# Weights of queries and keys fetched during the first attention, half of their cross products mirrored, and token transposes in four banks instead of two

## The chip, the cores and the metric

One core of a Trainium2 chip runs the whole program. The metric is the time of the device for one execution, in microseconds (us); smaller is better. The engines are TensorE (PE in the profile, its weight loads PEld), VectorE (DVE), ScalarE (ACT), GpSimd (POOL) and SyncE (SP, which here only issues DMAs). Each engine runs its own instructions in program order and waits on semaphores for the others.

## The reference

Two transformer blocks follow each other on `x`, four batches of 512 tokens with 256 features. What matters here lies between the two attentions:

```
x = x + ga * L0_attn(h)                        # decay attention, ends with rms norm, gate, out projection
h = layernorm(x) * (1 + cb) + sb
x = x + gb * L0_ffn(h)
# L0_ffn: x_norm = layer_norm(h); thought = x_norm[:, -1] @ agg_w + agg_b      (one row a batch)
#         4 times: thought += gelu(layer_norm(thought) @ d1_w + d1_b) @ d2_w + d2_b
#         out = h + sigmoid(h @ gate_w + gate_b) * (thought @ bc_w + bc_b); layer_norm(out) * gamma + beta
h = layernorm(x) * (1 + ca) + sa               # input of the second attention
q = rmsnorm(h @ wq.T + bq) ;  k = rmsnorm(h @ wk.T + bk)      # mean of squares over all 2048 columns
```

The means of squares of `q` and `k` are needed before the first head of the second attention. The kernel gets them from the 256x256 matrices `G = sum over heads of w.T @ w` (one for queries, one for keys), the cross term `c = sum of w.T @ bias` and the sum of squared biases: `|h w + b|^2 = h G h + 2 c h + |b|^2`. `G` is symmetric.

## The kernel before, in words

`build` runs blocks one after the other; at the end of a block all engines meet, and each phase of it that had taken semaphores (`sems`) clears them and adds one more meeting of all engines. Blocks: the start (inputs, modulation, first normalisation); `decay_attention` (16 pairs of heads x 4 batches, 64 units u, software-pipelined); the **residual block**; `middle`; `shifted_attention` (16 heads x 4 batches); the last two blocks.

**Loads.** `load_inputs` issues, behind what the start needs, the 13 DMAs of the feed-forward weights (`ffn0`). The weights of queries and keys (`wqk`, 2 DMAs of 2056 KB, with a bias column, 257 columns a head) are issued at the start of the residual block by `load_query_key_weights`.

**Unit of the decay attention.** In step u, GpSimd runs `split_y(u-1)` (the low half `yl` of the attention output), `sum_squares(u-1)` and `decays(u+1)`; TensorE's `project_out(u-1)` waits for `yl`; VectorE's `sum_out(u-1)` adds the projection to `acc` (1024 columns a batch, counted in `s_acc`).

**The residual block** is five phases in one block: `scaled_residual` (acc times its rms factor times the gate row BR, four 256-column operations a batch on VectorE, then x += acc of 1024 columns, on GpSimd for batch 0), `statistics` (bn_stats, bn_aggr), `normalise` (GpSimd computes 1/std and -mean/std in four small operations, ScalarE writes the normalised tiles), `to_features` (TensorE transposes; ScalarE and VectorE scale and shift into `hTf`; VectorE casts `hTh`; VectorE and GpSimd subtract `hTl`, L389 and L407), and `prepare_middle`. The last computes the four half matrices of G, n = (j, m) with j queries or keys and m the block of 128 rows, each as 16 matmuls of 257 columns. Two stand before the transposes of batches 0 and 1, two behind all transposes:

```
for n in ((0,), (1,), (), (), (2, 3))[b]:
    products(pe, n)
```

Then ScalarE and VectorE split each into `Gh` and `Gl`.

**`middle`** first runs the iteration over one row a batch with the gate projections `gate(0)` to `gate(7)` between its steps, then, batch by batch: `gated` (VectorE), `to_tokens` (TensorE transposes back to tokens into PSUM), `statistics1`, `scales1` (GpSimd, four small operations), `normalise1` (ScalarE, out of PSUM), `gain` and `add` (VectorE: acc times BR, x += acc, statistics again), `scales2`, `normalise2`, `to_features`, `modulate`, `high` (ScalarE), `low`, then `products` with G (4 a batch, 6 matmuls each), `times_h`, `totals`, `transpose_totals`, `mean_squares`, `rrms`, `spread`, `copy_spread`. The tokens of every batch go through the same two banks, so the transposes of batch b wait until all tiles of batch b-1 are normalised:

```
def token_tile(t):
    return ps[:, ba + t // 2 % 2, (t % 2) * D:(t % 2 + 1) * D]
def to_tokens(b):
    pe.wait_ge(s_o, KT * (b + 1))
    reach(pe, s_n, b * T)
```

The order of the calls on each engine is written out by hand and is the order of execution.

Of the kernel before, what the change touches and what calls it, by code (L numbers as in the profile page):

```python
# [107 lines left out]
def load_inputs(nc, g, ctx, block):  # L108
# [15 lines left out]
    def _(sp):  # L124
# [218 lines left out]
def to_features(nc, g, ctx, block, tag, shift, slots=2):  # L343
# [7 lines left out]
    xn_ready, beside_transposes = g.pop("xn_ready"), g.pop("beside_transposes", None)  # L351
# [5 lines left out]
    def _(pe):  # L357
        for b in range(B):
            if beside_transposes:
                beside_transposes(pe, b)  # L360
# [8 lines left out]
        if beside_transposes:  # L369
            beside_transposes(pe, B)  # L370
# [40 lines left out]
def decay_attention(nc, g, ctx, block):  # L411
# [6 lines left out]
    def sb(n, s, d=F32):  # L418
# [25 lines left out]
     s_qs, s_sqa, s_tot, s_mean) = sems(  # L444
# [5 lines left out]
            "sq_summed squares_total mean_done").split()])  # L450
# [6 lines left out]
    def _(sp):  # L457
        def body(h):

            reach(sp, s_w, 2 * h)  # L460
            reach(sp, s_dec, h)
            sp.dma_start(land[:, 0:1024], a["w0"][h]).then_inc(s_wl, 16)
            sp.dma_start(land[:, 1024:1024 + P + 2], a["dec0"][h]).then_inc(s_wl, 16)
            reach(sp, s_wo, h)
            sp.dma_start(oland[:], a["wo0"][h]).then_inc(s_ol, 16)

            reach(sp, s_st, 8 * h)
            sp.dma_start(mk[:], a["mask0"][h]).then_inc(s_ml, 16)
        with sp.Fori(1, N) as h:
            body(h)  # L470
# [251 lines left out]
    def _(pool):  # L722
# [42 lines left out]
        def step(h, b):  # L765
# [34 lines left out]
def scaled_residual(nc, g, ctx, block):  # L800

    tag, row, ve = "b_", 0, g["mean_eps"]
    rs = ctx.enter_context(nc.sbuf_tensor(tag + "rrms", [P, NT], F32))
    s_rs, s_sc, s_x = sems(nc, ctx, *[tag + n for n in ("s_rs", "s_sc", "s_x")])
    acc, x = g["acc"], g["x"]
    stats = g["statistics"]

    @block.vector
    def _(dve):
        for b in range(B):  # L810
            dve.wait_ge(s_rs, b + 1)
            for t in range(b * T, (b + 1) * T):
                dve.scalar_tensor_tensor(acc[:, t, :], acc[:, t, :], rs[:, t:t + 1], g["BR"][:, row, b, :],
                                         ALU.mult, ALU.mult).then_inc(s_sc, 1)
            if b:

                t = slice(b * T, (b + 1) * T)
                dve.wait_ge(s_sc, (b + 1) * T)
                dve.wait_ge(s_x, b)
                dve.tensor_tensor(x[:, t, :], x[:, t, :], acc[:, t, :], ALU.add).then_inc(s_x, 1)  # L820
                if b == 1:
                    stats(dve, 0, s_x, 1)
                stats(dve, b, s_x, b + 1)

    @block.gpsimd
    def _(pool):
        for b in range(B):
            t = slice(b * T, (b + 1) * T)
            pool.tensor_tensor(rs[:, t], ve[:, t], g["mhalf"][:, t], ALU.pow).then_inc(s_rs, 1)
        pool.wait_ge(s_sc, T)  # L830
        pool.tensor_tensor(x[:, 0:T, :], x[:, 0:T, :], acc[:, 0:T, :], ALU.add).then_inc(s_x, 1)


def prepare_middle(nc, g, ctx, block):

    wn, gr, w = g["wqk"], g["gram"], g["ffn0"]
    gwh, gwl = g["gate_w"]
    bsq = ctx.enter_context(nc.sbuf_tensor("k_bias_squares", [P, 2, H1], F32))
    ps = ctx.enter_context(nc.psum_tensor("k_ps", [P, 4, 512], F32))
    s_G, s_hi, s_c2, s_lo, s_bsq, s_bs, s_gwh, s_gwl = sems(nc, ctx, *["k_" + n for n in (  # L840
        "products hi cross lo bias_squared bias_summed gate_w_hi gate_w_lo").split()])

    def products(pe, n):

        j, m = n // KT, n % KT
        pe.wait_ge(g["s_wqk"][j], 16)
        for h in range(H1):
            mm = pe.matmul(ps[:, n, 0:D + 1], wn[:, j, h, m * P:(m + 1) * P], wn[:, j, h, :],
                           start=h == 0, stop=h == H1 - 1)
        mm.then_inc(s_G, 1)  # L850

    def beside_transposes(pe, b):
        for n in ((0,), (1,), (), (), (2, 3))[b]:
            products(pe, n)
    g["beside_transposes"] = beside_transposes

    def finish_vector(dve):
        for j in range(2):
            dve.wait_ge(g["s_wqk"][j], 16)
# [1369 lines left out]
```

## Time and profile before

| | us |
|---|---|
| median of 3 runs | 1801.98 (1800.38 to 1803.37) |
| the profiled execution, its own time | 1801.78 |
| its span, first to last instruction | 1800.0 |
| decay attention | 62 to 771 |
| residual block | 771.9 to 815.3 |
| middle | 817.7 to 930.2 |
| the rest | 932 to 1800 |

TensorE is busy 93% of the span, its weight loads 80%, VectorE 63%, ScalarE 42%, GpSimd 40%. The page's slices of 45 us show TensorE at 9 tenths or more in both attentions and lower between 765 and 945 us. Times below are us from the start of the span. In a timeline row the first number is the start, the second the duration (of a merged run of instructions, from the first start to the last end), and the bracket the idle time of the engine ahead of it and what ended it.

### The profile page before, as it was taken

Reading aid. Unit: us, or ns where it says so; the run is one execution under the profiler, and the core shown is the slowest. Engines: PE = TensorE matmul, PEld = TensorE weight load, DVE = VectorE, ACT = ScalarE, POOL = GpSimd, SP = SyncE. Lnnn points to the kernel's source line nnn. Section 1 sums busy time; section 2 is a strip of 40 time slices with the busy share of each in tenths; the row PEclk is TensorE's granted clock in tenths of the full one; section 3 lists DMA queues with packets and bytes.
Section 4 is the critical chain, followed back from the end, with each engine's and each line's share of the span. In section 5 each row is a group of like instructions: output and inputs, shape, how many; then the busy total and the mean of one; then the engine's idle time right before and its main releaser. Section 6 shows DMA issues by size and latency. Waiting matters only on the chain. (4 is left out here: it accounts for less than half of the span.)

```text
span 1800.0 us, 38358 instructions
## 1 busy us (share of the span) xinstructions
PE 1666.1 (93%) x13182; PEld 1439.9 (80%) x13182; DVE 1132.5 (63%) x2916; ACT 747.5 (42%) x1609; POOL 724.6 (40%) x675
## 2 busy tenths in 40 slices
PE   4799999999999999978579999999999999996697
PEld 1699999999999999864458888888888888885586
DVE  5366655656665555673746666666666666667676
ACT  3333334333334433333424444444444444443454
POOL 2255555555555555452431222222222222225455
PEclk8799999999999999989689999999999999998799
DMA  6000000000000000020001111111111111110001
GB/s 222 17 21 20 19 19 19 19 19 19 19 19 19 19 19 19 4 94 2 19 13 43 49 43 42 42 42 42 42 42 46 45 44 42 42 28 13 1 13 36
DMA packets 41827, 60.19 MB, mean 33 GB/s; under 512 B 6024, under 2 KB 32428, under 8 KB 41520
## 3 DMA queue, kind: packets, MB, share of 16 engines
q1 hardware_dynamic: 41776, 59.54, 11.3%
q8 instruction: 29, 0.48, 0.1%
q14 instruction: 22, 0.18, 0.0%
HBM read 40.64 MB, written 2.10 MB: 24 GB/s over the span
## 5 line engine op out<-in xcount | busy, mean ns | idle before, releaser
L1813 POOL TENSOR_TENSOR c_v<-c_v_raw,c_wv_and_bv 128x512 f32<-128x512 f32 x64 | 81.1, 1268 | 498.8 <-ACT c_v_raw L1642 498.8
L1660 ACT ACTIVATE c_probs<-c_masked_scores,c_minus_max_scaled,rrms 128x256 f32<-128x256 f32 x256 | 151.0, 591 | 102.3 <-DVE c_minus_max_scaled L1763 102.3
L1749 DVE TENSOR_TENSOR c_attnT_lo<-c_ps,c_attnT_hi 128x512 fp32r<-128x512 f32 x64 | 44.3, 692 | 195.3 <-ACT c_attnT_hi L1676 195.3
L103 PE MATMUL a_ps<-a_w_hi,hTh 128*128 128x256 f32 x512 | 151.5, 296 | 8.1 <-POOL a_w_lo L727 8.1
L104 PE MATMUL a_ps<-a_w_lo,hTh 128*128 128x256 f32 x512 | 145.7, 285 | 0.0
L105 PE MATMUL a_ps<-a_w_hi,hTl 128*128 128x256 f32 x512 | 145.2, 284 | 0.0
L652 DVE TENSOR_TENSOR a_k<-a_ps,a_sig_kv 128x512 f32<-128x512 f32 x64 | 44.2, 691 | 156.3 <-ACT a_sig_kv L606 156.3
L606 ACT ACTIVATE a_sig_kv<-a_ps 128x512 f32<-128x512 f32 x128 | 76.5, 598 | 139.1 <-PE a_ps L105 139.1
L1538 PE MATMUL c_ps<-c_wv_and_bv,hTf 128*128 128x128 f32 x1024 | 126.2, 277 | 0.0
L1550 PE MATMUL c_ps<-c_kT_wrapped,c_qT 128*64 128x256 f32 x1024 | 124.6, 385 | 1.4 <-DVE c_kT_wrapped L1716 1.4
L1538 PEld LDWEIGHTS c_ps<-c_wv_and_bv,hTf 128*128 128x128 f32 x1024 | 120.7, 194 | 0.0
L744 POOL TENSOR_TENSOR a_y_lo<-hTf,a_y_hi 128x512 fp32r<-128x512 f32 x64 | 83.0, 1297 | 89.9 <-ACT a_y_hi L636 89.9
L1726 DVE SCALAR_TENSOR_TENSOR acc<-c_ps,c_row_sum_recip,acc 128x256 f32<-128x256 f32 x256 | 111.6, 477 | 7.8 <-PE c_ps L105 1.1
L755 POOL TENSOR_TENSOR a_qT_decayed<-hTf,a_decays 128x512 f32<-128x512 f32 x64 | 81.6, 1275 | 80.8 <-DVE hTf L660 80.8
L667 DVE TENSOR_TENSOR hTf<-a_ps,masks 128x512 f32<-128x512 f32 x128 | 82.4, 686 | 50.4 <-PE a_ps L531 50.4
L103 PEld LDWEIGHTS a_ps<-a_w_hi,hTh 128*128 128x128 f32 x512 | 97.9, 191 | 16.4 <-POOL a_w_lo L727 8.8
L750 POOL TENSOR_TENSOR a_k_decayed<-a_k,a_decays 128x512 f32<-128x512 f32 x64 | 66.6, 1041 | 92.8 <-DVE a_k L652 83.4
L103 PE MATMUL a_ps<-hTh,a_w_hi 128*128 128x512 f32 x256 | 101.5, 397 | 0.0
L103 PE MATMUL c_ps<-hTh,c_w_hi 128*128 128x512 f32 x256 | 101.2, 395 | 0.0
L105 PE MATMUL c_ps<-hTh,c_w_lo 128*128 128x512 f32 x256 | 101.1, 395 | 0.0
L104 PE MATMUL a_ps<-hTl,a_w_hi 128*128 128x512 f32 x256 | 101.1, 395 | 0.0
L104 PE MATMUL c_ps<-hTl,c_w_hi 128*128 128x512 f32 x256 | 101.1, 395 | 0.0
(301 smaller groups left out, 5066.3 us busy)
## 6 DMA issues: line engine op xcount, KB each, us to landing
w_landing<-in_w SPq DMA_DIRECT2D x16, 512.0 KB, 3.2
c_v_from_half<-c_v SPq DMA_DIRECT2D x64, 128.0 KB, 2.2
d_b_then_w<-in_w SPq DMA_DIRECT2D x16, 384.0 KB, 3.0
c_v_from_half<-c_v SPq DMA_DIRECT2D x64, 96.0 KB, 2.2
wqk_and_biases<-in_wqk SPq DMA_DIRECT2D x2, 2056.0 KB, 10.3
BR<-in_wmod SPq DMA_DIRECT2D x2, 1536.0 KB, 9.7
rows_then_first<-in_w_ffn SPq DMA_DIRECT2D x16, 192.0 KB, 2.4
wo_landing<-in_wo SPq DMA_DIRECT2D x16, 128.5 KB, 2.1
```

Of the source, the lines that this page charges most:

```text
L103: pe.matmul(out, lh, rh, start=start, stop=False)
L104: pe.matmul(out, lh, rl, start=False, stop=False)
L105: return pe.matmul(out, ll, rh, start=False, stop=stop)
L606: act.activation(skv[:, 2 * i:2 * i + 2, :].rearrange("p t n -> p (t n)"), ps[:, bkv + i, :], ACT.Sigmoid).then_inc(s_sigkv, 1)
L667: ins = dve.tensor_tensor(s[:].rearrange("p (c i) -> p c i", c=T), ps[:, bsc + i, :].rearrange("p (c i) -> p c i", c=T), bcast(mk[:, i * P ...
L744: pool.tensor_tensor(yl[:], y, yh[:].bitcast(F32), ALU.subtract).then_inc(s_yl, 1)
L755: pool.tensor_tensor(qs[:, b % 2, :].rearrange("p (c i) -> p c i", c=T), q.rearrange("p (c i) -> p c i", c=T), bcast(dec[:, 0:P], 1, T), A ...
L1538: mm = pe.matmul(ps[:, bpv, t * P:(t + 1) * P], hTf[:, kt, c], wvb[:, kt * P:(kt + 1) * P], start=kt == 0, stop=kt == KT - 1)
L1550: mm = pe.matmul(score_tile(t)[r:r + HALF], qT[:, n:n + HALF], kx[:, n:n + KEYS], start=True, stop=True)
L1660: act.activation(pr[:, t, :], Sm[:, t, :], ACT.Exp, bias=nmq[:, t:t + 1], scale=rr[:, 2, b * T + t:b * T + t + 1], accum_out=den[:, b % 2, ...
L1726: ins = dve.scalar_tensor_tensor(d, ps[:, bo + t // 2, (t % 2) * D:(t % 2 + 1) * D], rd[:, b % 2, t:t + 1], d, ALU.mult, ALU.add)
L1813: pool.tensor_tensor(v[:, b % 2], v0[:], bcast(wvb[:, D:D + P], 1, T), ALU.add).then_inc(s_v, 1)
```

## The change

The order of work between the two attentions is rewritten, and what is fetched when:

- The 13 DMAs of the feed-forward weights leave the start and are issued in the residual block, the gate weights first, with a semaphore of their own. The two `wqk` DMAs are issued at the start of the decay attention into a persistent region that later holds the rows and landing buffers of the second attention; so the loads of its first head now wait for the last matmul that reads `wqk` (`s_G` of middle) instead of `s_bcr`.
- In the last pair of heads GpSimd multiplies `acc` of batches 0, 1, 2 by the gate row in the steps of batches 1, 2, 3, behind its other work of the step; the residual block then does x = acc*rms + x in one operation for these batches.
- The five phases become one function, `residual_features`, with its own hand-written order. VectorE computes variance+eps and -mean, GpSimd only the power and one product. `hTh` is cast on ScalarE. The transposes use six banks.
- Of G only the upper 128 rows of each matrix are computed there (2 x 16 matmuls of 257 columns). The left half of the lower rows is its mirror image (2 transposes each of `Gh` and `Gl`); the lower right quarter and its cross term come in middle, `rest_of_gram`, 16 matmuls of 129 columns each for queries and keys, between the token transposes.
- In middle the tokens of odd batches go to two other banks; the transposes of batch b wait for the tiles of batch b-2. `gated(2)` and `gated(3)` come earlier or later by a place, ScalarE does `normalise1(2)` and the copies of the new quarter before `normalise2(0)`, GpSimd `scales1(2)` before `scales2(0)`, `low(1)` moves to VectorE, and `spread` and `mean_squares` are spread among the last products.

```
--- before
+++ after
# load_inputs: the 13 ffn0 DMAs removed.  decay_attention, SyncE ahead of its loop:
+        for j in range(2):
+            sp.dma_start(g["wqk"][:, j], a["wqk1"][j]).then_inc(g["s_wqk"][j], 16)
# decay_attention, GpSimd, end of step(h, b):
+            if is_last(h, N) and b:
+                t = slice((b - 1) * T, b * T)
+                reach(pool, s_acc, u)
+                pool.tensor_tensor(acc[:, t, :], acc[:, t, :], bcast(g["BR"][:, 0, b - 1, :], 1, T), ALU.mult).then_inc(s_gain, 1)
# residual_features, TensorE:
+        gram(0, *range(H1))
+        gram(1, *range(4))
+        to_features(0)
+        gram(1, *range(4, 9))
+        to_features(1)
+        gram(1, *range(9, H1))
+        mirror(0)
+        to_features(2)
+        mirror(1)
+        to_features(3)
# VectorE (residual(b), b < 3: 4 x [x = acc * rrms + x], bn_stats, bn_aggr, var+eps, -mean;
# residual(3): acc * rrms * BR, then x += acc, then the same):
+        for b in range(3):
+            residual(b)
+        gram_low(0)
+        residual(3)
+        modulate(0)
+        modulate(1)
+        gram_low(1)
+        modulate(2)
+        low(1)
+        mirror_low(0)
+        [bias squares and their sums]
+        mirror_low(1)
+        modulate(3)
+        low(3)
# ScalarE:
+        gate weights hi; normalise(0); gram_high(0); normalise(1); modulate(0); normalise(2); modulate(1);
+        gram_high(1); normalise(3); high(0); high(1); modulate(2); mirror_high(0); high(2); mirror_high(1);
+        modulate(3); high(3)
# GpSimd:
+        rrms(0); rrms(1); rrms(2); scales(0); rrms(3); scales(1); gate weights lo; scales(2); scales(3); low(0); low(2)
# middle:
     def token_tile(t):
-        return ps[:, ba + t // 2 % 2, (t % 2) * D:(t % 2 + 1) * D]
+        return ps[:, (ba, bto)[t // T % 2] + t // 2 % 2, (t % 2) * D:(t % 2 + 1) * D]
-            reach(pe, s_n, b * T)
+            reach(pe, s_n, (b - 1) * T)
+        def rest_of_gram(j):
+            for h in range(H1):
+                mm = pe.matmul(ps[:, bG, j * 256:j * 256 + P + 1], wn[:, j, h, P:2 * P], wn[:, j, h, P:D + 1],
+                               start=h == 0, stop=h == H1 - 1)
+            mm.then_inc(s_G, 1)
         to_tokens(1)
+        pe.wait_ge(s_bbd, 1)
+        rest_of_gram(0)
         to_tokens(2)
+        rest_of_gram(1)
+        to_tokens(3)
+        pe.wait_ge(s_Gl, 2)
         to_features(0)
-        to_tokens(3)
         to_features(1)
         products(0, 0, 1, 2, 3)
# VectorE, after:
         gated(0) gated(1) gated(2) statistics1(0) [bias total] gated(3) statistics1(1) gain(0) add(0)
         statistics1(2) gain(1) add(1) [Gl of the quarter: 2, waits s_Gh, s_Gc] statistics1(3) gain(2) modulate(0)
         add(2) gain(3) add(3) modulate(1) times_h(0, 0, 1) low(1) times_h(0, 2, 3) modulate(2) ...
# ScalarE, after:
         normalise1(0) normalise1(1) normalise1(2) [waits s_G 2: Gh and c of the quarter] normalise2(0)
         normalise1(3) modulate(0) high(0) normalise2(1) modulate(1) high(1) normalise2(2) normalise2(3) ...
# GpSimd, after:
         scales1(0) scales1(1) scales1(2) scales2(0) scales1(3) scales2(1) low(0) scales2(2) scales2(3) low(2) ...
# TensorE, the tail after:
         products(3, 0) totals(2) products(3, 1) transpose_totals(2) spread(1) products(3, 2, 3)
         totals(3) spread(2) transpose_totals(3) spread(3)
```

## Rows read from the trace of the kernel before

**Rows 1.** Busy time by stretch: PE, PEld, DVE, ACT, POOL, PE clock, DMA share, GB/s.

```profile
771.00:817.60 46.60, 34.19 (x160) 29.23 (x160) 30.41 (x69) 13.38 (x29) 22.81 (x24) 0.89 0.23 91
...
855.00:931.90 76.90, 52.38 (x281) 40.11 (x280) 47.86 (x113) 27.90 (x50) 32.66 (x43) 0.78 0.04 11
```

**Rows 2.** Timeline of TensorE, residual block and first gates of middle.

```profile
779.94 9.62 PE L848 MATMUL k_ps<-wqk_and_biases 128*128 128x257 f32 x32 [9.47 <-DMA wqk_and_biases<-in_wqk]
...
790.27 7.12 PE L848 MATMUL k_ps<-wqk_and_biases 128*128 128x257 f32 x32
...
800.16 14.09 PE L848 MATMUL k_ps<-wqk_and_biases 128*128 128x257 f32 x64
817.69 0.38 PE L988 MATMUL t_ps<-const,hTf 128*4 128x128 f32 x2 [3.44 <-PEq L95]
...
818.52 0.50 PE L103 MATMUL t_ps<-hTh,gate_w_hi 128*128 128x512 f32 x1
...
823.05 0.28 PE L981 MATMUL t_ps<-const,acc 4*128 4x4 f32 x2
```

**Rows 3.** Timeline of VectorE from the end of attention to the end of the block.

```profile
770.75 0.17 DVE L719 TENSOR_SCALAR mean_eps<-a_ps 128x16 f32<-128x16 f32 x1
...
772.96 3.25 DVE L813 SCALAR_TENSOR_TENSOR acc<-acc,b_rrms,BR 128x256 f32<-128x256 f32 x8 [2.03 <-POOL b_rrms L829]
...
787.65 0.38 DVE L305 BATCH_NORM_AGGREGATE n_meanvar<-n_stats 128x2 f32<-128x6 f32 x4
...
799.22 2.01 DVE L397 CAST hTh<-hTf 128x1024 fp32r<-128x1024 f32 x1
...
814.83 0.42 DVE L867 TENSOR_TENSOR gram_lo<-k_ps,gram_hi 128x256 fp32r<-128x256 f32 x1 [4.53 <-ACT gram_c L876]
```

**Rows 4.** Timelines of GpSimd and of ScalarE in the residual block.

```profile
771.88 4.40 POOL L829 TENSOR_TENSOR b_rrms<-mean_eps,mhalf 128x4 f32<-128x4 f32 x4 [2.79 <-POOLq L95]
...
794.21 0.20 POOL L330 TENSOR_TENSOR n_mean_rstd<-n_meanvar,n_rstd 128x4 f32<-128x4 f32 x1
...
798.32 2.36 POOL L407 TENSOR_TENSOR hTl<-hTf,hTh 128x1024 fp32r<-128x1024 f32 x1 [3.58 <-DVE hTh L397]
...
791.26 2.07 ACT L339 ACTIVATE acc<-x,n_minus_mean_rstd,n_rstd 128x256 f32<-128x256 f32 x4 [2.59 <-POOL n_minus_mean_rstd L332]
...
799.93 0.78 ACT L379 ACTIVATE hTf<-n_t_ps,modT 128x512 f32<-128x512 f32 x1 [0.41 <-PE n_t_ps L366]
```

**Rows 5.** Timelines of VectorE and GpSimd in the last attention step.

```profile
763.26 1.22 DVE L690 TENSOR_TENSOR acc<-acc,a_ps 128x1024 f32<-128x1024 f32 x1 [0.19 <-PE a_ps L105]
...
766.57 1.27 POOL L744 TENSOR_TENSOR a_y_lo<-hTf,a_y_hi 128x512 fp32r<-128x512 f32 x1 [4.03 <-ACT a_y_hi L636]
```

**Rows 6.** Timelines of middle behind its iteration: TensorE, VectorE, ScalarE, GpSimd.

```profile
877.05 1.97 PE L1053 MATMUL t_ps<-const,acc 128*128 128x128 f32 x8 [0.18 <-ACT acc L1293]
...
859.13 1.42 DVE L1179 BATCH_NORM_STATS2 t_stats<-t_ps 128x6 f32<-128x256 f32 x4 [0.73 <-PE t_ps L1044]
...
869.82 1.19 DVE L1193 TENSOR_TENSOR x<-x,acc 128x1024 f32<-128x1024 f32 x1
...
872.86 1.93 ACT L1287 ACTIVATE acc<-t_ps,t_minus_mean_rstd,t_rstd 128x256 f32<-128x256 f32 x4 [6.92 <-POOL t_minus_mean_rstd L1360]
...
883.51 1.05 ACT L1304 CAST hTh<-hTf 128x1024 fp32r<-128x1024 f32 x1
...
869.98 1.11 POOL L1354 TENSOR_SCALAR t_var_eps<-t_meanvar 128x4 f32<-128x4 f32 x1 [6.01 <-DVE t_meanvar L1182]
```

**Rows 7.** TensorE in the products with G, and the last operation of middle (ScalarE).

```profile
888.21 0.78 PE L103 MATMUL t_ps<-hTh,gram_hi 128*128 128x512 f32 x1
...
891.03 0.39 PE L104 MATMUL t_ps<-hTl,gram_hi 128*128 128x512 f32 x1
...
900.12 1.25 PE L1077 MATMUL t_ps<-w_d_w,const 128*32 128x256 f32 x16 [1.89 <-DVE w_d_w L1216]
...
929.61 0.59 ACT L1312 COPY d_w_then_rbk<-t_ps 128x512 f32<-128x512 f32 x1 [1.31 <-PE t_ps L1091]
```

More of the change, by code:

```diff
@@ L808, in _, with residual @@
     @block.vector
     def _(dve):
-        for b in range(B):
-            dve.wait_ge(s_rs, b + 1)
+        def residual(b):
+            dve.wait_ge(s_rs0, b + 1)
             for t in range(b * T, (b + 1) * T):
[L813 to L857, printed above, removed]
@@ new lines, in _, with rrms, scales, low @@
+    @block.gpsimd
+    def _(pool):
+        def rrms(b):
+            pool.tensor_tensor(rs0[:, tiles(b)], g["mean_eps"][:, tiles(b)], g["mhalf"][:, tiles(b)], ALU.pow).then_inc(s_rs0, 1)
+        def scales(b):
+            t = tiles(b)
+            pool.wait_ge(s_ve, b + 1)
+            pool.tensor_tensor(rs[:, t], ve[:, t], g["mhalf"][:, t], ALU.pow).then_inc(s_rs, 1)
+            pool.wait_ge(s_rs, b + 1)
+            pool.wait_ge(s_ng, b + 1)
+            pool.tensor_tensor(nm[:, t], ng[:, t], rs[:, t], ALU.mult).then_inc(s_nm, 1)
+        def low(b):
+            pool.wait_ge(s_hi, b + 1)
+            pool.tensor_tensor(hTl[:, :, cols(b)], hTf[:, :, cols(b)], hTh[:, :, cols(b)].bitcast(F32),
+                               ALU.subtract).then_inc(s_lo, 1)
+        rrms(0)
+        rrms(1)
+        rrms(2)
+        scales(0)
+        rrms(3)
+        scales(1)
@@ L901, in middle @@
+        low(0)
+        low(2)
 def middle(nc, g, ctx, block):
@@ L1315, in _ @@
         normalise1(1)
+        normalise1(2)
+        act.wait_ge(s_G, 2)
+        for j in range(2):
+            act.copy(Gh[:, j, 1, P:2 * P], ps[:, bG, j * 256:j * 256 + P]).then_inc(s_Gh, 1)
+            act.mul(c2[:, j, 1:2], ps[:, bG, j * 256 + P:j * 256 + P + 1], 2.0).then_inc(s_Gc, 1)
         normalise2(0)
+        normalise1(3)
         modulate(0)
-        normalise1(2)
         high(0)
@@ L1321, in _ @@
         modulate(1)
-        normalise1(3)
         high(1)
         normalise2(2)
+        normalise2(3)
         modulate(2)
@@ L1327, in _ @@
         copy_totals(0)
-        normalise2(3)
         copy_totals(1)
@@ L1392, in _ @@
             rrms(b)
-def load_query_key_weights(nc, g, ctx, block):
-    @block.sync
-    def _(sp):
-        for j in range(2):
-            sp.dma_start(g["wqk"][:, j], g["args"]["wqk1"][j]).then_inc(g["s_wqk"][j], 16)
 def shifted_attention(nc, g, ctx, block):
```

281 lines of the change are left out of this document (190 added, 91 removed).

## The prediction

> **What bounds the kernel now.** I read the busy times by stretch first: the residual block and middle are where no engine is full. TensorE does 34.2 us of work in the 46.6 us around the residual block and 52.4 in the 76.9 behind middle's iteration, at mean clocks of 0.89 and 0.78 [rows 1]. Both attentions keep TensorE at 9 tenths, and the change adds almost nothing there. So the question is which wait ends last in these two places.
>
> In the residual block TensorE waits 9.47 us for the weights of queries and keys, and then has 128 matmul records: 9.62 us for the first 32 (two records a matmul; the block began at half clock), 7.12 for the next 32 at full clock, 14.09 for the last 64, which stand behind every transpose and end at 814.25 [rows 2]. The split of the last quarter on VectorE ends the block at 815.25 [rows 3]. VectorE, ScalarE and GpSimd form a second chain beside it: rms factors from 771.88, residual, statistics, normalising, then casts until about 808.8. Middle's TensorE starts at 817.69 [rows 2].
>
> Behind the iteration the batches go round a ring: VectorE's statistics, GpSimd's four small operations, ScalarE's normalising, and only then TensorE's next transposes. ScalarE waits 6.92 us for GpSimd, GpSimd 6.01 for VectorE, and TensorE as long for ScalarE [rows 6]. From 888.21 the products with G make TensorE the bound, with one wait of 1.89 us; the last copy ends at 930.2 [rows 7].
>
> **The start, the feed-forward loads, the fetch: 0.** The 13 loads stood behind all that the start waits for in one queue. In the residual block they have 30 us before middle reads them. Fetching `wqk` at 62 us puts 4.1 MB ahead of the loads of attention's second pair of heads. Its price, by the 9.47 us that TensorE waited for it, is about 10 us of delay for a load that is due some 30 us later. I take 0; without that cover it would be 10.
>
> **GpSimd's three products at the end of attention: +0.3.** Nearest row: a subtraction of 1024 columns, 2.36 us [rows 4]. The first two fit between the last operation of a step and the next `split_y`. The third waits for `sum_out` (ends 764.48), so runs 764.55 to 766.9, and `split_y(63)` began at 766.57 [rows 5]: +0.3 for `yl`, `project_out` and the end. If VectorE blocks it for one of its operations, +1.2; not below 0.
>
> **The residual block: -13.35.** Its start stays 771.9. VectorE, from 772.96: an operation of four times 256 columns is half of the 3.25 us, 1.63; statistics 1.42 and 0.38; the two tiny ones and waits 0.3. A batch is 3.72, so batches 0 to 2 end at 784.1; `gram_low(0)` 0.4; batch 3 keeps the 1024-column add (1.2): its variance is ready at 789.4 [rows 3, 6]. GpSimd: power 1.1 (a quarter of 4.40), product 0.20, waits: 790.9. ScalarE: `normalise(3)` 2.07, 792.95. Then its own queue sets the end: `high(0)` and `high(1)` 0.95 apart, 794.9; `modulate(2)` 0.7, a mirror copy 0.25, `high(2)` 0.95, a mirror copy 0.25, `modulate(3)` 0.7: 797.8 [rows 4, 6].
> VectorE meanwhile has `low(1)` ready at 794.95, but GpSimd's `low(0)` runs from 794.0 to 796.35, and such an operation makes VectorE wait: the cast at 799.22 took 2.01 us beside `hTl` on GpSimd from 798.32 to 800.68 [rows 3, 4]. So `low(1)` ends at 797.45, the mirror copies and bias squares at 798.4, `modulate(3)` at 799.2, `high(3)` at 800.3, `low(3)` at 801.6. With +0.3 from attention 801.9, against 815.25: -13.35.
> TensorE lies beside it. `gram(0)` needs 7.1 us from 772.0 and a quarter of `gram(1)` 1.8, so `to_features(0)` starts at 780.9 against tiles ready at 780.5; the rest of `gram(1)` (5.3) and three lots of transposes (1.0 each) end at 789.6, and from then it waits, for `gram_low(1)` (791.3) and the last tiles (792.95). If the clock is half at the start, gram loses 2.5 us (9.62 against 7.12 [rows 2]) and still ends before these waits. Hence the fetch alone is not the gain: 64 of 128 matmul records and the tail behind the transposes leave the path, and the elementwise chain, shortened, is left.
>
> A place where rule and trace part: VectorE's eight operations with two SBUF inputs ran in 3.25 us under GpSimd's powers [rows 3, 4], so I charge nothing. The Trainium skill (SBUF — State Buffer, Who interferes with whom) says that when a VectorE operation has two SBUF inputs and a GpSimd one reads SBUF, the second to issue fully blocks for the whole instruction of the first. By that rule two powers would stand in VectorE's first batch and the block would end 2.1 us later; it is a rival below.
>
> **Leaving the block: -1.5.** With one phase's semaphores, VectorE's end at 770.92 to GpSimd's start at 771.88 is 0.96 us; with five phases, 815.25 to 817.69 is 2.44 [rows 2 to 4]. The new block has one. Between 0 and -1.5.
>
> **Middle's start: +0.7.** TensorE was idle 3.44 us and ran the 12 matmuls of the first two gates from 818.52 to 823.05, 4.5 us, part at full and part at half clock [rows 2]. Now it is idle from 794 to 803, so that I take half clock for all: 12 times 0.43, double the 0.23 between the neighbours of the row at 891.03 [rows 7], is 5.1 us, and 0.1 for the transposes ahead of them. At full clock it would be -1.7.
>
> **Middle behind the iteration: +0.2.** I use the old clock, iteration unchanged, `gated(0)` at 855.66.
> VectorE: six gates of 0.665, `statistics1(0)` 859.65 to 861.5 (1.42 + 0.38), bias, `gated(3)` to 863.0, `statistics1(1)` to 864.8. GpSimd needs 2.0 to 2.4 us for its four operations, ScalarE 1.93 [rows 6]: batch 0 is normalised at 865.9, where it had been at 865.94. TensorE fills the wait: `to_tokens(1)` at 861.0, `rest_of_gram(0)` to 866.3 (32 records of 0.13, the spacing of 128-column ones at full clock), `to_tokens(2)` to 867.3, `rest_of_gram(1)` to 871.5, `to_tokens(3)` to 872.5. So 8.4 us of TensorE cost nothing, even at half clock, as batch 3's statistics come at 878.5.
> `gain(0)` and `add(0)` end at 870.1, `statistics1(2)` at 871.9, `gain(1)` and `add(1)` at 876.0. But GpSimd's `scales1(2)` is ready at 871.98, as VectorE starts two 1024-column operations, and the row for that case is 1.11 us for an operation that takes 0.23, beginning with the add of 1.19 [rows 6]. It is done at 875.8; ScalarE normalises batch 2 to 877.8 and copies the quarter to 878.5. VectorE, next in order at `Gl`, **stands still from 876.0 to 878.5**. Behind it are `statistics1(3)` (880.95), GpSimd `scales1(3)` (884.6), ScalarE `normalise1(3)` (886.6), `modulate(0)` and `high(0)` (888.3), `normalise2(1)` (890.4), TensorE `to_features(1)` at half clock (1.97 [rows 6]): products start at 892.0, not 888.21: **3.8 us later**.
> They then run without holes, since VectorE finished `add(3)` at 890.9 and not 899.4: the wait of 1.89 us, the half clock that followed it (about 1.5) and small gaps go. 96 product matmuls, the totals, transposes and spreads, in the new order, end at 923.4 (before 921.8), the last `totals` and `rrms` chain at 930.4 against 930.2. Bounds: if GpSimd slips in between gain and add, everything is 1 us earlier; if the holes do not close, 3.8 later.
>
> **Sum.** +0.3 is in -13.35; -13.35 - 1.5 + 0.7 + 0.2 = -13.95. The profiled execution took 1801.78 (span 1800.0); so 1787.8, and the median stands 0.2 above it: **1788.0**.
>
> **Rivals.**
> - *The forecast*, 0.62: 1785 to 1790.5.
> - *Middle keeps its late start.* The 3.8 us of the products stay, if GpSimd's and ScalarE's queues, in series, open holes later too. For: the stop at `Gl`. Against: `add(3)` ends 8.5 us earlier. 1791.8; 0.11.
> - *GpSimd is not held up.* Its small operations slip in between VectorE's, -1.0 in middle; `low(1)` gets ahead of `low(0)`, -1.5; the stop at `Gl` shrinks, -1: 1784.5. Against: the 1.11 us. 0.12.
> - *GpSimd's powers hold VectorE*, in every batch where they meet two-input operations: +2.1: 1790.1. Against: eight operations in 3.25 us. 0.05. (This is the rule of the Trainium skill above.)
> - *The fetch was hidden anyway*: if the elementwise chain, not TensorE, had set the block's end, only some 7 us would go (808.8, where the casts ended, to 802): 1795. Against: TensorE's last 14.09 us stand wholly behind the transposes. 0.04.
> - *Slower: TensorE's clock stays at half through the products.* 96 matmuls at 0.43 instead of 0.232 us cost 19: 1807. It decides from 14 us on, some 70 matmuls. For: 9 idle us ahead of middle, and a long stretch of waits. Against: after 888.21 the full pace was back by 891.03 [rows 7]. 0.03. The Trainium skill (TensorE: Matmul & The Clock Gate, Seeing it yourself) tells of a clock that stayed low for over 50 us; no trace here shows it.
>
> The remaining 0.03 is scattered, 0.02 of it within 0.2%.
>
> What a measurement of this kernel can tell is about 0.2%, 3.6 us: faster 0.95, same 0.02, slower 0.03. The range 1784 to 1792 holds the first four cases with the edges of two of them cut, and leaves out the last two.
>
> **What would show it.** Right: no DMA wait ahead of the first weights' matmul; the block from 772 to about 802, its last operation `low(3)`; the next start under 1.1 us later; VectorE idle about 2.5 us ahead of the quarter's `Gl`; products 3.8 us later relative to `gated(0)`, and almost no wait in them; attention as long as before within 1 us. Wrong: VectorE's residual operations stretched by GpSimd's; `split_y` late in more steps than the last; a middle that is longer by over 3 us from first to last.

## The result, and the profile after

The changed kernel takes **1782.07 us** (median of 4 runs, 1780.75 to 1783.01) against 1801.67 us (4 runs): ratio 0.989, 95% interval 0.9878 to 0.9902. That is 19.6 us less. Forecast was 1788.0, from a sum of -13.95, with a range of 1784 to 1792: the time lies 2 us below the range. The profiled execution took 1781.59 us with a span of 1779.6.

Each stretch, from the last operation of one stage to that of the next, in us of each trace's span:

| stretch | before | after | difference | forecast |
|---|---|---|---|---|
| start and decay attention, to the end of `mean_eps` | 770.92 | 762.72 | -8.20 | +0.3 |
| residual block, to its last operation | 44.34 | 32.40 | -11.94 | -13.65 |
| to TensorE's first operation of middle | 2.43 | 0.90 | -1.53 | -1.5 |
| to the end of the first two gates | 5.36 | 6.47 | +1.11 | +0.7 |
| iteration, to `gated(0)` | 32.61 | 32.62 | 0 | 0 |
| behind the iteration, to the last copy | 74.54 | 74.90 | +0.36 | +0.2 |
| all behind middle | 869.80 | 869.55 | -0.25 | 0 |
| sum | | | -20.4 | -13.95 |

The busy times of the two stretches in the changed kernel (columns as in [rows 1]):

```profile
762.70:796.00 33.30, 19.57 (x100) 16.54 (x101) 25.80 (x72) 16.47 (x31) 16.45 (x15) 0.83 0.28 89
834.30:911.50 77.20, 53.04 (x346) 42.60 (x345) 48.25 (x116) 28.46 (x54) 32.86 (x43) 0.89 0.04 12
```

TensorE has 19.6 us of work in the residual block where it had 34.2 [rows 1]; VectorE with 25.8 of 33.3 us is now its fullest engine. Behind the iteration TensorE's busy time is nearly what it was (53.0 against 52.4 [rows 1]), though 64 matmul records of the quarters were added: the mean granted clock is 0.89 instead of 0.78.

The timeline of TensorE in the changed kernel, against [rows 2]:

```profile
763.87 8.94 PE L838 MATMUL k_ps<-then_keys_norm_and_first 128*128 128x257 f32 x40 [1.61 <-PEq L95]
...
783.21 0.30 PE L858 MATMUL k_ps<-const,gram_hi 128*128 128x128 f32 x1 [1.91 <-issue]
...
784.80 1.94 PE L849 MATMUL k_ps<-const,acc 128*128 128x128 f32 x8 [1.18 <-ACT acc L941]
796.02 0.59 PE L1101 MATMUL t_ps<-const,hTf 128*4 128x128 f32 x2 [9.27 <-PEq L95]
...
797.47 0.79 PE L103 MATMUL t_ps<-hTh,gate_w_hi 128*128 128x512 f32 x1
...
802.49 0.28 PE L1094 MATMUL t_ps<-const,acc 4*128 4x4 f32 x2
```

The wait of 9.47 us for the weights is gone, the matrix work begins 1.2 us after the attention, and TensorE is done with its last transposes (784.80 + 1.94) 8 us before VectorE ends the block at 795.12. VectorE, against [rows 3], then GpSimd and ScalarE, against [rows 4]:

```profile
762.55 0.17 DVE L710 TENSOR_SCALAR mean_eps<-a_ps 128x16 f32<-128x16 f32 x1
764.77 1.67 DVE L880 SCALAR_TENSOR_TENSOR x<-acc,k_rrms,x 128x256 f32<-128x256 f32 x4 [2.06 <-POOL k_rrms L985]
...
768.49 1.66 DVE L880 SCALAR_TENSOR_TENSOR x<-acc,k_rrms,x 128x256 f32<-128x256 f32 x4
...
786.66 2.53 DVE L905 TENSOR_TENSOR hTl<-hTf,hTh 128x1024 fp32r<-128x1024 f32 x1 [2.84 <-ACT hTh L952]
789.12 0.28 DVE L915 CAST gram_lo<-k_ps 128x128 fp32r<-128x128 f32 x1
789.32 2.21 DVE L928 TENSOR_TENSOR k_bias_squares<-then_keys_norm_and_first 128x16 f32<-128x16 f32 x2
...
791.92 0.80 DVE L900 TENSOR_SCALAR hTf<-k_ps,modT 128x512 f32<-128x512 f32 x1
793.89 1.23 DVE L905 TENSOR_TENSOR hTl<-hTf,hTh 128x1024 fp32r<-128x1024 f32 x1 [1.17 <-ACT hTh L952]
```

```profile
768.59 1.24 POOL L990 TENSOR_TENSOR k_rstd<-k_var_eps,mhalf 128x4 f32<-128x4 f32 x1 [1.67 <-DVE k_var_eps L895]
...
785.76 2.35 POOL L997 TENSOR_TENSOR hTl<-hTf,hTh 128x1024 fp32r<-128x1024 f32 x1 [3.12 <-ACT hTh L952]
...
788.48 2.91 POOL L997 TENSOR_TENSOR hTl<-hTf,hTh 128x1024 fp32r<-128x1024 f32 x1 [0.37 <-ACT hTh L952]
...
782.67 2.07 ACT L941 ACTIVATE acc<-x,k_minus_mean_rstd,k_rstd 128x256 f32<-128x256 f32 x4 [1.98 <-POOL k_minus_mean_rstd L993]
```

Batches follow each other by 3.72 us (764.77, 768.49), `low(1)` takes 2.53 us beside GpSimd's `low(0)` (785.76 to 788.11), and the two tiny bias products take 2.21 us beside `low(2)` (788.48 to 791.39).

Middle behind its iteration, against [rows 6] and [rows 7]:

```profile
841.09 3.84 PE L1172 MATMUL t_ps<-then_keys_norm_and_first 128*128 128x129 f32 x32 [0.98 <-DVE t_bias_total L1359]
...
846.86 3.74 PE L1172 MATMUL t_ps<-then_keys_norm_and_first 128*128 128x129 f32 x32
...
860.27 1.94 PE L1166 MATMUL t_ps<-const,acc 128*128 128x128 f32 x8 [8.80 <-ACT acc L1425]
870.03 1.97 PE L1166 MATMUL t_ps<-const,acc 128*128 128x128 f32 x8 [7.82 <-ACT acc L1425]
871.65 0.78 PE L103 MATMUL t_ps<-hTh,gram_hi 128*128 128x512 f32 x1
...
903.66 1.07 PE L1197 MATMUL t_ps<-w_d_w,const 128*32 128x256 f32 x16 [0.84 <-DVE w_d_w L1342]
...
858.29 0.49 DVE L1371 TENSOR_TENSOR gram_lo<-t_ps,gram_hi 128x128 fp32r<-128x128 f32 x2 [2.16 <-ACT gram_c L1452]
```

The rest of the Gram matrices sits in the waits; VectorE stands still 2.16 us before the quarter's `Gl`; the products start 36.54 us behind `gated(0)` (871.65 - 835.11) where it was 32.55, and run with one wait of 0.84 us.

**Where the surplus comes from.** The attention, whose code hardly changed, is 8.2 us shorter. Its groups by line and shape show which work: first the kernel before, then the changed one, both from 100 to 740 us (busy us, mean ns of one):

```profile
L104 PE MATMUL a_ps<-a_w_lo,hTh 128*128 128x256 f32 x471 | 133.0, 282 | 0.0
L105 PE MATMUL a_ps<-a_w_hi,hTl 128*128 128x256 f32 x470 | 132.4, 282 | 0.0
...
L104 PE MATMUL a_ps<-a_wo_lo,a_y_hi 128*128 128x256 f32 x236 | 66.4, 281 | 0.0
```

```profile
L105 PE MATMUL a_ps<-a_w_hi,hTl 128*128 128x256 f32 x474 | 131.3, 277 | 0.0
L104 PE MATMUL a_ps<-a_w_lo,hTh 128*128 128x256 f32 x474 | 131.3, 277 | 0.0
...
L104 PE MATMUL a_ps<-a_wo_lo,a_y_hi 128*128 128x256 f32 x240 | 67.9, 283 | 0.0
```

The matmuls of keys and values (L103 to L105, 24 a unit, the weights `a_w_hi` or `a_w_lo` as 256 moving columns against a tile of the split input `hTh` or `hTl`) are shorter, those of the out projection of the same shape (12 a unit, `a_wo_*` against `a_y_*`) are not. TensorE is busy all the time there, at full clock in both (granted 1.00). A finer measure is the mean time from one start to the next: 120.0 ns before, 114.2 ns after for L104 and L105 of keys and values; 24 x 64 units x 5.8 ns = 8.9 us, a little more than the whole surplus. Added up over the whole attention, from each matmul's start to the next start, keys and values go from 192.6 to 184.8 us, the 512-column matmuls with the same weights from 178.9 to 177.4, the out projection from 91.2 to 91.8, and no other group of the attention moves by more than 0.1: -8.7 us together. The instructions of these groups are the same. What differs is where the attention's tiles lie: the allocations beneath them changed, so that each starts 96 bytes per partition higher (`a_w_hi` at byte 178656, not 178560; `hTh` stays at 81440).

### The profile page after: what moved, and what is told of

Read it like the earlier page. It is cut to its first block and busy times, and to the rows that moved or that the text cites. A ratio compares the mean times of both kernels' runs of the same rounds, so it can differ in the third digit from the quotient of the medians.

```text
span 1779.6 us, 38326 instructions
## 1 busy us (share of the span) xinstructions
PE 1644.2 (92%) x13186; PEld 1422.5 (80%) x13186; DVE 1128.9 (63%) x2921; ACT 750.5 (42%) x1615; POOL 724.5 (41%) x668
## 5 line engine op out<-in xcount | busy, mean ns | idle before, releaser
L103 PE MATMUL a_ps<-a_w_hi,hTh 128*128 128x256 f32 x512 | 149.8, 293 | 8.1 <-POOL a_w_lo L718 8.1
L105 PE MATMUL a_ps<-a_w_hi,hTl 128*128 128x256 f32 x512 | 143.0, 279 | 0.0
L104 PE MATMUL a_ps<-a_w_lo,hTh 128*128 128x256 f32 x512 | 142.9, 279 | 0.0
L103 PEld LDWEIGHTS a_ps<-a_w_hi,hTh 128*128 128x128 f32 x512 | 97.3, 190 | 16.4 <-POOL a_w_lo L718 8.8
L105 PE MATMUL c_ps<-hTh,c_w_lo 128*128 128x512 f32 x256 | 101.7, 397 | 0.0
L103 PE MATMUL c_ps<-hTh,c_w_hi 128*128 128x512 f32 x256 | 101.3, 396 | 0.0
L104 PE MATMUL c_ps<-hTl,c_w_hi 128*128 128x512 f32 x256 | 101.1, 395 | 0.0
L105 PE MATMUL a_ps<-hTh,a_w_lo 128*128 128x512 f32 x256 | 100.8, 394 | 0.0
L103 PE MATMUL a_ps<-hTh,a_w_hi 128*128 128x512 f32 x256 | 100.8, 394 | 0.0
```

The lines of the kernel that those rows point to most:

```text
L103: pe.matmul(out, lh, rh, start=start, stop=False)
L104: pe.matmul(out, lh, rl, start=False, stop=False)
L105: return pe.matmul(out, ll, rh, start=False, stop=stop)
```

## The experiments

Times are medians, with the ratio to the kernel before on the same chip. "Spacing" is the mean start to start just described, `kv` for keys and values, `out` for the out projection, from 100 to 740 us of the trace. The place of a tile is its address modulo 128 bytes; that of `hTh` and `hTl` is 32 in all. "w" are the projections' split weights `a_w_hi` and `a_w_lo`, "y" the split input of the out projection, `a_y_hi` and `a_y_lo`; "others" are the tiles from `a_wo_scaled` on up to y. "Length" is that of the attention, from its first matmul to the end of `mean_eps`, in us. It is given instead of the end because the first matmul comes at 65.5 to 65.7 us in some of these profiled executions and at 66.8 to 67.1 in others, also where nothing ahead of it was edited; why is open.

| run | w | others | y | kv ns | out ns | length | time | ratio, 95% |
|---|---|---|---|---|---|---|---|---|
| before | 0 | 32 | 32 | 120.0 | 118.3 | 705.4 | 1801.5 to 1802.7 | |
| before_pad32 | 32 | 64 | 64 | 118.5 | 118.8 | 704.1 | 1802.3 | 0.9989 to 1.0008 |
| before_pad64 | 64 | 96 | 96 | 117.6 | 118.7 | 703.6 | 1801.6 | 0.9986 to 1.0006 |
| before_pad96 | 96 | 0 | 0 | 114.3 | 119.3 | 696.4 | 1793.9 | 0.9937 to 0.9970 |
| before_w96_rest32 | 96 | 32 | 32 | 117.0 | 119.4 | 701.0 | 1797.7 | 0.9972 to 0.9991 |
| after | 96 | 0 | 0 | 114.2 | 119.2 | 697.1 | 1782.1 | 0.9878 to 0.9902 |
| after_pad32 | 0 | 32 | 32 | 118.4 | 119.2 | 704.6 | 1788.2 | 0.9903 to 0.9936 |
| after_w0_rest0 | 0 | 0 | 0 | 118.0 | 119.4 | 704.6 | 1789.6 | 0.9914 to 0.9944 |
| after_y64 | 96 | 0 | 64 | 113.9 | 116.1 | 692.2 | 1777.6 | 0.9858 to 0.9891 |
| after_rest64_y0 | 96 | 64 | 0 | 116.8 | 116.3 | 699.7 | 1785.4 | 0.9891 to 0.9922 |
| after_sig32 | 96 | 0, sigmoids and gate 32 | 0 | 113.9 | 118.1 | 695.5 | 1781.8 | 0.9869 to 0.9902 |
| after_kv32 | 96 | 0, k, v, decayed k 32 | 0 | 117.3 | 118.2 | 701.5 | 1785.7 | 0.9893 to 0.9926 |
| after_wo32 | 96 | 0, out weights, decayed q 32 | 0 | 115.8 | 117.9 | 699.2 | 1784.8 | 0.9885 to 0.9918 |

### Is it the place?

```
+            attention0.enter_context(nc.sbuf_tensor("pad", [P, 24], F32))     # 8, 16 or 24; ahead of the landing tiles
```

96 bytes: 

> The kernel before, with 96 bytes per partition of unused SBUF put ahead of the decay attention's tiles, so that they lie at the very addresses that they have in the changed kernel; nothing else differs. Theory 1 (place in SBUF): the attention loses about 8 us, because the 24 matmuls of a unit's keys and values stand 0.1137 us apart instead of 0.1195 us (24 x 64 units x 0.0058 = 8.9 us); attention's end at about 762.5 instead of 770.9 us, the kernel at about 1793.5 us. Theory 2 (something else of the change did it: the weights' transfers that no longer run ahead of the attention, or GpSimd's products at its end): spacing stays at 0.1195 us, end at 770.9 us, time within 1 us of the kernel before.

32 bytes: 

> As the run with 96 bytes, with 32 bytes: the split weights of the projections start at 32 past a multiple of 64 bytes, and the tiles behind them at a multiple of 64. If only the place within 64 bytes counts: as with 96 bytes, about 8 us faster, spacing 0.1137 us. If the place within 128 bytes counts: between, or as before. Theory 2: no change within 1 us.

64 bytes: 

> As the run with 96 bytes, with 64 bytes: the place within 64 bytes is that of the kernel before, the one within 128 bytes is not. If the place within 64 bytes counts: no change, spacing 0.1195 us, within 1 us of the kernel before. If that within 128 bytes counts: some gain. Theory 2: no change.

The same line with 8 words in the changed kernel: 

> The changed kernel with 32 bytes per partition of unused SBUF ahead of the decay attention's tiles, which puts them back to the place within 128 bytes that they have in the kernel before. Theory 1: the attention is 8.3 us longer again (its last VectorE operation ends at about 771 instead of 762.7 us), the kernel at about 1790.5 us, 11 us under the kernel before, with nothing else of the change undone. Theory 2: as the changed kernel, 1782 us.

An unused tile of 96 bytes gives every tile of the attention the address that it has in the changed kernel. It makes the kernel before 8.4 us faster and its attention 9.0 us shorter, and its rows become those of the changed kernel:

```profile
L105 PE MATMUL a_ps<-a_w_hi,hTl 128*128 128x256 f32 x472 | 130.8, 277 | 0.0
L104 PE MATMUL a_ps<-a_w_lo,hTh 128*128 128x256 f32 x472 | 130.8, 277 | 0.0
...
L104 PE MATMUL a_ps<-a_wo_lo,a_y_hi 128*128 128x256 f32 x240 | 67.9, 283 | 0.0
```

No transfer, no operation of GpSimd and no order was touched, so theory 2 has fallen. 32 and 64 bytes give nothing in the kernel's time and 1.3 and 1.8 us of the attention's length: the place within 64 bytes alone doesn't decide. And 32 bytes in the changed kernel take most of the gain away: the attention is 7.5 us longer, the kernel takes 1788.2 us. (Its profile was the longest of its four executions, 1789.5.)

### Which tiles?

```
 # before_w96_rest32: as before_pad96, and behind a_w_lo
+    sb("pad_w", [P, 8])
 # after_w0_rest0: 32 bytes ahead of the attention's tiles, and behind a_w_lo
+    sb("pad_w", [P, 24])
```

> The kernel before with 96 bytes of unused SBUF ahead of the attention's tiles and 32 bytes more behind the split weights of the projections, so that the landing tiles and the split weights lie where the changed kernel has them and all tiles behind them (out projection, k, v, states, gates, y) keep their place within 128 bytes. Theory 1a, the weights' own place decides (they are read against the split inputs, which lie at 32 past a multiple of 128): as with 96 bytes everywhere, spacing 0.1137 us, about 1794 us. Theory 1b, the place of the tiles behind them decides: spacing 0.1195 us, about 1802 us.

> The changed kernel with the split weights of the projections moved by 32 bytes to a multiple of 128 bytes, and all tiles behind them left at their place within 128 bytes. Theory 1c (what counts is the distance between the two operands of a matmul within 128 bytes, 64 being fast): distance 32, spacing 117 to 120 ns instead of 114, attention 4 to 8 us longer, 1786 to 1790 us. Rival (the place of the tiles behind them decides): 1782 us, spacing 114 ns.

Neither 1a nor 1b alone: the weights' move is worth about half (117.0 ns, 4.4 of 9.0 us of length). But without it the others' place is worth nothing (118.0 ns, 704.6 us, as in after_pad32). The expectation for after_w0_rest0, 1786 to 1790 us, held. In all these runs the landing tiles ahead of w, which DMAs fill, moved together with w; that they are the ones and not w, no run excludes.

```
 # after_y64: ahead of a_y_hi, the attention's last but one tile
+    sb("pad_y", [P, 16])
 # after_rest64_y0: the same, and behind a_w_lo
+    sb("pad_w", [P, 16])
```

> The changed kernel with 64 bytes of unused SBUF ahead of the attention's last two tiles, the split y, so that y lies 64 bytes past a multiple of 128 and the out projection's weights at a multiple of 128. In the fast case of the projections the two operands of a matmul lie 64 bytes apart modulo 128. Theory 1c, this distance decides: the 12 matmuls of the out projection go from 0.119 to about 0.113 us, 12 x 64 x 0.006 = 4.6 us less, about 1777.5 us. If it is the place of the weights alone, or of other tiles: no change, 1782 us within 1.

> The changed kernel with the tiles behind the projections' weights moved by 64 bytes and the split y by 64 more, so that the out projection's weights lie at 64 and y at 0 past a multiple of 128 bytes: the distance of the run with y alone moved, at swapped places; the projections' weights keep theirs. Theory 1c (distance): as with y moved, about 1777.5 us, out projection's spacing 116 ns. Rival (y's own place at 64, or the weights' at 0, decides): 1782 us, spacing 119 ns.

With y alone moved the out projection goes from 119.2 to 116.1 ns (its mean from 283 to 279), and the kernel from 1782.1 to 1777.6. The time came as expected, but only half of it by the way expected: added up as above, the out projection gives 2.3 us, keys and values, whose matmuls don't read y, give 1.7, and the 512-column matmuls 1.0.

```profile
L104 PE MATMUL a_ps<-a_wo_lo,a_y_hi 128*128 128x256 f32 x240 | 66.9, 279 | 0.0
```

With the out weights at 64 and y at 0 it is 116.3 ns: the two places may be swapped, which speaks for the distance of 64 bytes between the two operands. In that the expectation held. Its time was wrong (1785.4, not 1777.5), since the same move cost keys and values 2.6 ns of spacing through tiles that their matmuls don't read: against after_y64 they take 5.5 us more and the 512-column matmuls 2.1.

```
 # after_sig32: ahead of sig_kv 8 words, behind gate 24.  after_kv32: ahead of k 8, behind v 24.
 # after_wo32: ahead of decays 8, behind qT_decayed 24.
```

> The changed kernel with the sigmoids of keys and values and the gate (written by ScalarE, read by VectorE) moved by 32 bytes from a multiple of 128; all else at its place within 128 bytes. Moving every tile behind the split weights by 32 or 64 bytes took the projections' spacing from 114 to 117 ns. Theory S, these tiles are the ones: about 117 ns, 3.5 to 4 us slower, 1786 us. Else 114 ns and 1782 us.

> The changed kernel with k, the decayed k and v (written by VectorE and GpSimd, read by TensorE and GpSimd) moved by 32 bytes from a multiple of 128, all else at its place. Theory K, these tiles are the ones: about 117 ns, 1786 us. Else 114 ns and 1782 us.

> The changed kernel with the decays, the out projection's weights and the decayed q moved by 32 bytes, all else at its place. Theory W, the place of these decides the projections' spacing (it would have to be through the tiles that other engines write while the projections run): about 117 ns, 1786 us. Else 114 ns; then only the out projection's own 12 matmuls, at a distance of 32 bytes from y instead of 0, can move: 119 ns to 117.5, at most 1.2 us faster.

The sigmoids and the gate cost nothing. k, decayed k and v do, 4.5 us of keys and values: their rows in after_kv32 are

```profile
L105 PE MATMUL a_ps<-a_w_hi,hTl 128*128 128x256 f32 x477 | 133.9, 281 | 0.0
L104 PE MATMUL a_ps<-a_w_lo,hTh 128*128 128x256 f32 x476 | 133.4, 280 | 0.0
```

and the out weights with the decayed q cost half as much (115.8 ns, 2.2 us), between the two times expected; theory K held, theory S fell. Both groups hold tiles that GpSimd writes in every unit (decayed k, decayed q), the harmless group holds none; but the runs moved them with others, so that this is a guess, not shown. Each of the three runs also moved the tiles behind its second padding by 128 bytes, y among them, which leaves their place modulo 128 but not modulo 256.

### The parts of the change

```
 # after_bias_first, VectorE: the two products and two sums (behind a wait for the weights) stand ahead of
         for b in range(3):
             residual(b)
 # after_late_fetch: the loop that issues the wqk DMAs moves to the head of residual_features' SyncE part
 # after_tokens_two_banks:
-        return ps[:, (ba, bto)[t // T % 2] + t // 2 % 2, (t % 2) * D:(t % 2 + 1) * D]
+        return ps[:, ba + t // 2 % 2, (t % 2) * D:(t % 2 + 1) * D]
-            reach(pe, s_n, (b - 1) * T)
+            reach(pe, s_n, b * T)
```

> The changed kernel with VectorE's squares of the biases and their sums (two tiny products, two sums) ahead of the first residual operation, where VectorE stands idle for 2 us, instead of behind low(1) and the first mirror copy, where they ran 2.21 us beside GpSimd's low(2). Theory: they then take some 0.5 us in idle time, modulate(3) comes 2.2 us earlier if it isn't held itself, high(3) after it, and low(3) waits for GpSimd's low(2): block's end 2.0 to 2.4 us earlier, 1779.8 us. Rival: the next VectorE operation takes the place of the one held up, and only 0 to 0.7 us is gained.

1780.12 us (ratio 0.9865 to 0.9898). The block takes 30.00 instead of 32.40 us, as the theory had it; in the time 2.0 us of that show. VectorE there:

```profile
765.10 0.32 DVE L919 TENSOR_TENSOR k_bias_squares<-then_keys_norm_and_first 128x16 f32<-128x16 f32 x2 [1.01 <-PEq L95]
...
788.05 2.54 DVE L905 TENSOR_TENSOR hTl<-hTf,hTh 128x1024 fp32r<-128x1024 f32 x1 [2.84 <-ACT hTh L953]
790.51 0.47 DVE L915 CAST gram_lo<-k_ps 128x128 fp32r<-128x128 f32 x2
790.90 0.80 DVE L900 TENSOR_SCALAR hTf<-k_ps,modT 128x512 f32<-128x512 f32 x1
792.87 1.23 DVE L905 TENSOR_TENSOR hTl<-hTf,hTh 128x1024 fp32r<-128x1024 f32 x1 [1.17 <-ACT hTh L953]
```

The same two products take 0.32 us, though GpSimd's powers on four columns run at the same time; beside a subtraction of 1024 columns they took 2.21. `modulate(3)` at 790.90 runs beside `low(2)` (789.86 to 792.79) without being held; one of its two inputs is in PSUM. The Trainium skill (SBUF — State Buffer, Who interferes with whom) has it that a VectorE operation with two SBUF inputs and a GpSimd one that reads SBUF exclude each other for a whole instruction. The wait beside `low(2)` agrees; the 0.32 us under the powers don't.

> The changed kernel with the two transfers of the weights of queries and keys issued at the start of the residual block, ahead of the feed-forward weights, instead of at the start of the attention. Theory (the early fetch matters, though it is not the whole gain): TensorE waits some 8 us for them, the first Gram matrix and the transposes behind it come 8 us later, of which the block shows 4 to 7 us, about 1787 us. Rival (the fetch was hidden anyway, the elementwise chain sets the end): within 1 us of the changed kernel. Attention unchanged in either case.

1795.34 us (ratio 0.9954 to 0.9977), 13.3 us slower than the changed kernel; expected were 4 to 7 or nothing, so both theories missed. The block alone is 12.8 us longer. One row each of TensorE, ScalarE and VectorE:

```profile
778.35 11.18 PE L838 MATMUL k_ps<-then_keys_norm_and_first 128*128 128x257 f32 x40 [14.69 <-DMA then_keys_norm_and_first<-in_wqk]
...
788.38 0.42 DVE L911 TENSOR_TENSOR gram_lo<-k_ps,gram_hi 128x256 fp32r<-128x256 f32 x1 [11.01 <-ACT gram_c L957]
...
778.98 0.62 ACT L964 CAST gate_w_hi<-w_gate_w 128x512 fp32r<-128x512 f32 x1 [19.13 <-DMA w_gate_w<-in_gate_w]
```

The new order waits for both transfers ahead of its first matmul, 14.69 us, where the kernel before needed only the first, 9.47 [rows 2]; the gate weights queue behind them and hold ScalarE's first normalising; and `gram_low(0)`, in order ahead of `residual(3)`, holds VectorE for 11 us. The block takes 45.19 us, longer than before the change. So this order of work pays only together with the early fetch; the 6.3 us by which this run is still faster than the kernel before are less than the attention's 8.

> The changed kernel with the token transposes of every batch in the same two banks again, those of batch b waiting for all tiles of batch b-1; everything else of the change stays. Theory (the four banks feed the ring behind the iteration): the second batch's tokens wait for the first's normalising, some 7 us, the rest of the Gram matrices stands behind them, and the products with G start 2 to 6 us later; of that 1.5 to 5 us show at the end, about 1785 us. Rival (products start late anyway): within 1 us of the changed kernel, 1782 us. If longer than 6 us, the four banks are worth more than the whole of what middle lost by the change.

1788.9 us (ratio 0.9916 to 0.9946), 6.8 us slower: the branch "over 6 us".

```profile
845.13 0.45 PE L1157 MATMUL t_ps<-const,sqacc 128*128 128x128 f32 x1 [5.07 <-ACT acc L1419]
...
854.93 0.30 PE L1157 MATMUL t_ps<-const,sqacc 128*128 128x128 f32 x1 [3.28 <-ACT acc L1419]
...
863.86 0.30 PE L1157 MATMUL t_ps<-const,sqacc 128*128 128x128 f32 x1 [2.64 <-ACT acc L1419]
...
877.92 0.77 PE L103 MATMUL t_ps<-hTh,gram_hi 128*128 128x512 f32 x1
```

In each batch TensorE waits for the batch before to be normalised, the quarters' matmuls stand behind that wait, and the products start 43.12 us behind `gated(0)` instead of 36.54. Middle behind the iteration takes 81.4 us, against 74.5 before the change and 74.9 with four banks: in the new order, which was written for four banks, they just pay for the Gram work that was moved there.

### Both together

```
 # after_best: y of the first attention at 64, bias squares first, and in the second attention
+    sb("pad_w", [P, 8])        # ahead of c_w_hi, [P, 24] behind c_w_lo
+    sb("pad_y", [P, 16])       # ahead of c_attnT_hi
```

> The changed kernel with what the runs so far point to: y of the first attention moved by 64 bytes (-4.5 us), bias squares ahead of the first residual operation (-2.0), and in the second attention the split head output moved by 64 bytes against its out projection's weights (12 matmuls x 64 units x 3 to 5 ns = 2.3 to 3.8 us), and the projections' split weights by 32 bytes to a distance of 64 from the inputs (12 matmuls of 512 columns, x 64 x 3 ns = 2.3 us). Sum 1769 to 1771.5 us. Rival: in the second attention another engine or the matmuls' own length sets the pace, and only the first two count: 1775.5 us.

**1772.25 us** (5 runs, 1771.04 to 1774.02; ratio 0.9834, 0.9821 to 0.9847), the fastest of all. All behind middle takes 866.06 instead of 869.55 us. Of the 4.6 to 6.1 us expected there 3.5 came: the spacing of the second attention's out projection went from 118.4 to 116.8 ns, that of its 512-column matmuls from 233.7 to 230.1 ns. The rival, 1775.5 us, fell.

## Why the prediction was wrong, step by step

- **The start, the loads, the fetch: 0.** Right: the attention begins within 0.13 us of before, and with the fetch of 4.1 MB it takes 697.1 us, without it at the same addresses (before_pad96) 696.4, and of these 0.6 us 0.3 are GpSimd's products below.
- **GpSimd's products at the end of attention, +0.3.** As worked out: 2.36 us each (the last from 756.05); `yl` starts 0.40 us behind the end of `y_hi` (757.97) where it had been 0.07, and from the last `sum_out` but one to the attention's end it is 6.75 us where it was 6.44. **But the sentence around it, "Both attentions keep TensorE at 9 tenths, and the change adds almost nothing there", is the step that failed**: I took an unchanged instruction stream for an unchanged duration and gave the attention no term but this +0.3, "as long as before within 1 us". It ended 8.2 us earlier because its tiles came to lie 96 bytes elsewhere; before_pad96 shows that with the padding alone, 8.4 us. The diff showed it: two blocks of allocations beneath the attention's tiles were taken away and one put there.
- **The residual block, -13.65 (counted from the attention's end) against -11.94.** The 3.72 us a batch, the 2.07 of `normalise(3)`, `low(1)` behind `low(0)` and the end at `low(3)` came as forecast. The missed size: the bias squares, which I put with the mirror copies into 0.95 us, are two-input operations and ran into `low(2)`, 2.21 us. The wait that I had charged to `low(1)` I left out one operation later: -11.94 is 1.7 short of -13.65. after_bias_first takes 2.4 us out of the block by moving them.
- **Leaving the block, -1.5.** -1.53.
- **Middle's start, +0.7.** +1.11: half clock as forecast (first gates 0.43 us apart), TensorE had been idle 9.27 us. The 12 gates took 5.02 us (5.1); under-sized were the four small matmuls ahead of them, for which I had added 0.1: 1.45 us (796.02 to 797.47) where it had been 0.83.
- **Behind the iteration, +0.2.** +0.36, with its two halves as told: products 3.99 us later (3.8), then given back since the holes closed: from the first product to the last copy 38.4 us instead of 42.0.
- **Rivals.** "Powers hold VectorE" fell: the 4 operations at 768.49 took 1.66 us under the power from 768.59. "Fetch hidden anyway" fell: the block lost 11.9 us and not some 7, and after_late_fetch is slower. "Middle keeps its late start" fell: +0.36. The slower rival didn't occur: full pace was back within 2.2 us of the products' start (873.79). "GpSimd is not held up" fell too: `low(1)` came second. So none of the rivals was the reason why the time lay below the range; a shorter attention was not among them.

With the attention's tiles back at their old place (after_pad32) the change is worth 14.0 us by medians on one chip (1802.28 - 1788.24), next to the forecast's 13.95. That they agree so closely is partly chance: by the profiled executions it is 12.3 (1801.78 - 1789.51), in which the attention began 1.3 us later than before, the block is again 1.7 us longer than forecast, and the attention 0.8 us shorter than before.

## What to carry to other kernels

An allocation added, removed or resized moves every tile behind it, and where TensorE is the bound that alone can outweigh half of the edit under study: compare the duration of unchanged groups first, and before crediting a change, pad the kernel before to the same addresses. In this kernel it paid to place two tiles that the same matmul reads 64 bytes apart modulo 128; other tiles' places count too, so that each padding has to be measured, and it costs one unused tile to try. Where an order is written by hand, go through every two-input VectorE operation beside a long GpSimd one, the tiny ones too.

## What the runs showed of the hardware that was not expected

- Matmuls of 256 moving float32 columns stand 120 ns apart or 114 ns by the places of tiles alone. In every run with w and the inputs 64 bytes apart modulo 128 they were closer than in every run at another distance, though at the edge by 0.3 ns only (after_kv32 117.3, before_pad64 117.6), and the same holds for y and its weights (116.1 and 116.3 against 117.9 and more); 512-column ones of the second attention moved from 233.7 to 230.1 ns.
- The spacing also rose from 114.2 to 117.3 ns when k, v and decayed k were moved by 32 bytes (and the tiles behind them by 128). The Trainium skill (SBUF — State Buffer, SBUF: two separate sides) says that on the engines' side only the port pair shared by VectorE and GpSimd causes contention and that TensorE never waits for anyone. By that rule after_kv32 would have been as the changed kernel; it was 3.6 us slower, and its attention 4.5 us longer. The measurement decides.
- What stays open: which access it is that takes TensorE's time there, whether w or the landing tiles that always moved with it count, whether the place modulo 256 or more also plays (before and after_pad32 have the same places modulo 128 and differ by 1.6 ns, 120.0 and 118.4; after_sig32 has an out spacing of 118.1 at the places of 119.2), and which of k, v and decayed k carries it.
